# First contribution of each layer written, not added: no clearing of the accumulator tiles

**Trace summary.** The page is one execution under the profiler, slowest core; times in us unless marked ns, Lnnn a source line. Parts: engine busy times, 40 slices in busy tenths (PEclk is TensorE's granted clock), DMA queues, the critical chain, the costliest instruction groups (busy, mean ns, idle before and its releaser), DMA issues.

```text
span 1059.5 us, 16659 instructions
## 1 busy us (share of the span) xinstructions
PE 973.7 (92%) x5894; PEld 857.5 (81%) x5894; DVE 802.2 (76%) x1785; ACT 417.0 (39%) x1025; POOL 450.3 (43%) x633
## 2 busy tenths in 40 slices
PE   5799949999995689999999999999999999999876
PEld 4677737777774679999999999999999999999655
DVE  5767886855657887787787787787788778787676
ACT  5132265233332434334334434344334433433553
POOL 6965244111104743433443443443443343575552
PEclk9999978999998899999999999999999999999898
DMA  9421101111100301011011011011011010010002
GB/s 351 155 76 48 34 26 60 61 61 61 71 1 28 132 2 60 2 40 61 1 41 60 2 41 60 2 41 61 1 41 55 7 41 26 6 61 31 1 1 80
DMA packets 12043, 52.67 MB, mean 50 GB/s; under 512 B 1712, under 2 KB 2096, under 8 KB 8880
## 3 DMA queue, kind: packets, MB, share of 16 engines
q1 hardware_dynamic: 11952, 51.47, 13.6%
HBM read 49.37 MB, written 2.10 MB: 49 GB/s over the span
## 4 chain that ended last, share of the span: by engine, by line
PE 79%; DVE 11%; POOL 5%; issue 3%; ACT 2%; DMA 0%; DVEq 0%; ACTq 0%; POOLq 0%
PE bank L1172 19%; PE bank L1174 19%; PE bank L1173 19%; PE bank L1277 5%; PE bank L1278 5%; PE bank L1402 4%; PE bank L1442 3%; PE bank L1283 2%; PE bank L1284 2%; DVE stats L796 2%; DVE stats L811 1%; POOL probs L598 1%; DVE xn_lo L832 1%; DVE sq_lo L887 1%; DVE acc L869 1%
## 5 line engine op out<-in xcount | busy, mean ns | idle before, releaser
L598 POOL TENSOR_SCALAR probs<-probs,row_inv 128x128 f32<-128x128 f32 (+1 forms) x256 | 104.3, 429 | 137.1 <-DVE row_inv L1145 137.1
L736 ACT ACTIVATE probs<-probs,neg_max 128x128 f32<-128x128 f32 (+1 forms) x256 | 113.6, 445 | 98.0 <-DVE neg_max L1055 98.0
L557 POOL TENSOR_TENSOR qT<-q_by_cos,q_by_sin 128x512 f32<-128x512 f32 x64 | 82.5, 1289 | 157.4 <-DVE q_by_sin L1026 157.4
L1021 DVE TENSOR_TENSOR q_by_cos<-bank,cos_sin_T 128x512 f32<-128x512 f32 x64 | 44.2, 691 | 66.1 <-PE bank L1174 61.9
L1026 DVE TENSOR_TENSOR q_by_sin<-bank,cos_sin_T 64x512 f32<-64x512 f32 x128 | 88.2, 689 | 4.0
L722 ACT ACTIVATE pT_hi<-bank 128x512 fp32r<-128x512 f32 x96 | 57.3, 598 | 72.6 <-PE bank L1402 72.6
L1047 DVE CUSTOM_DVE_ANT_0 probs<-bank,masks 128x128 f32<-128x128 f32 (+1 forms) x256 | 77.9, 350 | 1.5 <-PE bank L1442 0.5
L1030 DVE TENSOR_TENSOR pT_lo<-bank,pT_hi 128x512 fp32r<-128x512 f32 x96 | 65.4, 682 | 15.3 <-ACT pT_hi L722 12.2
L1172 PE MATMUL bank<-xn_hi,qkv_even_hi 128*128 128x256 f32 x256 | 74.9, 292 | 0.0
L1172 PE MATMUL bank<-xn_hi,qkv_odd_hi 128*128 128x256 f32 x256 | 74.3, 290 | 0.0
L1174 PE MATMUL bank<-xn_hi,qkv_even_lo 128*128 128x256 f32 x256 | 72.3, 282 | 0.0
(11 more groups left out here) (182 smaller groups left out, 3299.7 us busy)
## 6 DMA issues: line engine op xcount, KB each, us to landing
f_raw<-f_w SPq DMA_DIRECT2D x14, 768.0 KB, 4.2
wo_raw<-a_wo SPq DMA_DIRECT2D x8, 1024.0 KB, 5.3
qkv_even_raw<-l_qkv SPq DMA_DIRECT2D x4, 1536.0 KB, 6.3
qkv_odd_raw<-l_qkv SPq DMA_DIRECT2D x4, 1536.0 KB, 6.3
lwo_even_raw<-l_wo SPq DMA_DIRECT2D x4, 1024.0 KB, 5.1
lwo_odd_raw<-l_wo SPq DMA_DIRECT2D x4, 1024.0 KB, 4.9
a_raw<-a_w SPq DMA_DIRECT2D x8, 320.0 KB, 2.9
x<-x_in SPq DMA_DIRECT2D x8, 256.0 KB, 4.3
```

Of the source, the lines that this page charges most:

```text
L557: nc.gpsimd.tensor_tensor(qT[:, b % 2, :, 2 * j:2 * j + 2, :].rearrange("p t h c -> p h t c"), q_by_cos[:].rearrange("p (h t c) -> p h t c ...
L598: nc.gpsimd.tensor_scalar(probs[:, c], probs[:, c], row_inv[:, j:j + 1], 1.0, ALU.mult, ALU.mult).then_inc(probs_set, 1)
L736: nc.scalar.activation(probs[:, c], probs[:, c], ACT.Exp, bias=neg_max[:, j:j + 1], scale=SCALE, accum_out=row_sum[:, j:j + 1]).then_inc(e ...
```

**Old kernel.**

- median of three runs: 1064.95 us
- the profiled execution: time, span: 1061.29 us, 1059.5 us
- TensorE (PE) busy: 973.7 us, 92%
- VectorE (DVE) busy: 802.2 us, 76%
- ScalarE (ACT) busy: 417.0 us, 39%
- GpSimd (POOL) busy: 450.3 us, 43%
- chain that ended last: PE 79%, DVE 11%, POOL 5%, issue 3%, ACT 2%
- memsets of `acc` (L446): 24, median 523 ns each
- first use of `acc`, L869 / L976 / L1066: median 741 / 684 / 684 ns each

**Computes.**

```python
x = x + _layernorm(_L0_attn_ref(_layernorm(x), ...))   # linear attention, 8 heads with a memory M, z
x = x + _layernorm(_L0_ffn_ref(_layernorm(x), ...))    # ternary gate/up/down, 1792 hidden units
x = x + _layernorm(_L1_attn_ref(_layernorm(x), ...))   # 32 heads on 8 key/value heads, 4 x 256 tokens, window 128
x = x + _layernorm(_L1_ffn_ref(_layernorm(x), ...))    # dequantized 512 x 512 product plus bias

# linear attention: output = sum over heads of (num / den) @ Wo.T
# ffn:              output = (silu(x @ gate.T) * (x @ up.T)) @ down.T
# window attention: output = sum over heads of (softmax(q k^T) v) @ wo
```

**Patch.** The memsets and the semaphore `acc_zero` with its three waits are gone. In each sublayer's first round VectorE writes `acc` from the PSUM bank with a `tensor_scalar` (times `rden`, or times 1) where it had added to the cleared tile; later rounds are as before.

```diff
-            def clear_acc(k):
-                for t in range(TILES):
-                    pool.wait_ge(xn_turned, k * TILES + t + 1)
-                    nc.gpsimd.memset(acc[:, t, :], 0.0).then_inc(acc_zero, 1)
...
-            clear_acc(0)
             prepare_head(1, 1, True)
...
-            clear_acc(1)
...
             norm(2)
-            clear_acc(2)
...
-                    if not first:
-                        dve.wait_ge(a_acc, 8 * h + t - 7)
+                    if first:
+                        nc.vector.tensor_scalar(acc[:, t, :], bank[4 + t % 4][:, :], rden[:, t:t + 1], None, ALU.mult)\
+                            .then_inc(a_acc, 1)
+                        return
+                    dve.wait_ge(a_acc, 8 * h + t - 7)
...
-                    dve.wait_ge(acc_zero, TILES)
...
-            dve.wait_ge(acc_zero, 2 * TILES)
...
+                    if first:
+                        nc.vector.tensor_scalar(acc[:, t, :], bank[4 + t % 4][:, :], 1.0, None, ALU.mult)\
+                            .then_inc(f_acc, 1)
+                    else:
                         dve.wait_ge(f_acc, 8 * p + t - 7)
...
-                    if isinstance(w, int) and w == 0:
-                        dve.wait_ge(acc_zero, 3 * TILES)
                     dve.wait_ge(l_out, 2 * w + t + 1)
                     r = 2 * ((b - 2) % 4) + t
-                    if not (isinstance(w, int) and w == 0):
-                        dve.wait_ge(l_acc, 2 * w)
+                    if w < 4:
+                        nc.vector.tensor_scalar(acc[:, r, :], bank[6 + t][:, :], 1.0, None, ALU.mult)\
+                            .then_inc(l_acc, 1)
+                        return
+                    dve.wait_ge(l_acc, 2 * w)
```

More of the change, by code:

```diff
@@ L194, in build @@
         xn_lo_set = sem("xn_lo_set")
-        acc_zero = sem("acc_zero")
         a_loaded = [sem(f"a_loaded{s}") for s in range(2)]
@@ L973, in pair @@
                     dve.wait_ge(f_down, 8 * p + t + 1)
-                    if not first:
+                    if first:
+                        nc.vector.tensor_scalar(acc[:, t, :], bank[4 + t % 4][:, :], 1.0, None, ALU.mult)\
+                            .then_inc(f_acc, 1)
+                    else:
                         dve.wait_ge(f_acc, 8 * p + t - 7)
-                    nc.vector.tensor_tensor(acc[:, t, :], bank[4 + t % 4][:, :], acc[:, t, :], ALU.add)\
-                        .then_inc(f_acc, 1)
+                        nc.vector.tensor_tensor(acc[:, t, :], bank[4 + t % 4][:, :], acc[:, t, :], ALU.add)\
+                            .then_inc(f_acc, 1)
                     if t == TILES - 3 and not last:
```

**Outcome.** New time over old: 0.9962, so close to no change.

The changed kernel takes 1061.05 us in the median of 14 runs (1056.08 to 1063.15), the kernel before 1064.85 us (1061.95 to 1067.35): a ratio of 0.9962 with a 95% interval of 0.9949 to 0.9975, or 1064.85 x 0.0038 = 4.0 us less (2.7 to 5.4). The prediction was 1062.6 us in a range of 1059.0 to 1065.5; it gave a gain of over 0.3% a chance of 0.28 and a time within 0.3% one of 0.64. The measured gain is 0.38% (0.25 to 0.51).

The account below looks back on a forecast made before the run. TensorE was taken to bound the kernel nearly everywhere, so only what GpSimd holds up nearby could come back. Terms 0 + 1.5 + 0.8 = 2.3 us took 1064.95 to 1062.6 us, range 1059.0 to 1065.5.

Parts of the forecast that it names:

- The step on the third clearing: Ahead of the window attention's first slot: low parts shrink without GpSimd's additions beside them, TensorE's 2.15 us wait shortens; gain 1.5 us.
- The step on the first clearing: Kernel start, head 1: TensorE's waits of 0.26 us for weights and 0.51 us for a low part go; gain 0.8 us.
- the rival that the prediction named as the way to a slower kernel: GpSimd's work, moved 3.7 us, stretches two or three awaited VectorE operations by 1.1 us; 1066 to 1068 us; slower, chance 0.08.
- The steps on the second clearing and on the writing: Ffn: VectorE held by ScalarE's silu, 1.49 us, not zeros, so free; writing instead of adding mostly off the path: nothing.

**Why the prediction was right, and where its terms were off.**

**The cause.** Of the 4.0 us, 2.7 us (1.5 to 3.7) come from the third clearing, the eight memsets, 3.8 us together, that GpSimd ran ahead of the window attention's first slot. They pushed GpSimd's additions for `qT` and `k_rotated` onto the moment in which VectorE makes the low parts of the next weights, and the two engines held each other up: the low parts took 3.84 us instead of 2.24. Taking out this clearing alone had a ratio of 0.9975 (0.9965 to 0.9986) to the kernel before; keeping it and only moving it behind `k_rotated` gave the same (0.9973, 0.9959 to 0.9986); taking it out and putting other GpSimd additions beside those low parts gave nothing that can be measured (1.0000, 0.9983 to 1.0016). In the eight traces the distance from the last `rstd` of the norm to the first transpose of probabilities sorts the kernels by this alone (the low parts are those of `qkv_odd` and the two of `lwo_even`):

| kernel | low parts, us | distance, us |
|---|---|---|
| before | 2.03 + 1.81 | 31.64 |
| writing alone, all memsets kept | 1.98 + 1.81 | 31.01 |
| first clearing alone out | 2.03 + 1.81 | 31.58 |
| first and second out, third kept | 1.86 + 1.81 | 31.86 |
| third out, other additions beside the low parts | 0.95 + 2.98 | 31.92 |
| third clearing moved behind `k_rotated` | 0.95 + 1.29 | 29.40 |
| third clearing alone out | 0.95 + 1.29 | 29.29 |
| the whole change | 0.95 + 1.29 | 29.34 |

**The step on the third clearing: right in mechanism, too small in the traces.** It said that not the 3.7 us on the chain come back, since VectorE is occupied until 363.0 us anyway, but about 1.5 us, by which the low parts shrink without GpSimd's additions beside them. They shrank by 3.84 - 2.24 = 1.60 us, and from the start of the first low part to the product that waits behind them it took 5.86 us before and 4.24 to 4.25 us in the three kernels in which they no longer meet these additions. Counted from the `rstd` that product came 1.1 to 1.7 us sooner (12.32 us before, 10.58 with the third clearing alone out, 11.18 in the changed kernel). So far the term was right.

What it left out lies behind that product. In the 7 us there TensorE's granted clock was 0.76 in the kernel before (a mean over stretches at 1.2 and at 2.4 GHz; 1.00 is 2.4 GHz throughout), which had waited 2.15 us ahead of it, and 0.76 to 0.79 in three of the four other kernels with waits of 2.15 or 2.69 us; it was 1.00 in the fourth, and 1.00 in all three kernels that waited 0.94 or 1.01 us. From that product to the first scores (the products of q and k) the kernels at the lower clock took 7.06 to 7.37 us, those at 1.00 took 6.55 to 6.56. That the shorter wait kept the clock up is what these eight traces suggest; no run here shows it, as one kernel waited 2.15 us and kept 1.00. From the scores to the first transpose of probabilities the three kernels with short waits took between 0.3 us less and 0.2 us more than the kernel before. Together the term is 2.2 to 2.4 us in the traces and 2.7 us in the timed runs, whose interval of 1.5 to 3.7 begins at the forecast size.

**The step on the first clearing: wrong, as half of the mechanism was left out.** It counted 0.8 us: 0.26 us for weights that came late, and 0.51 us for a low part made beside GpSimd's weight sums, "which now run earlier". Both waits are gone, but the sums now meet other operations of VectorE, for which the sum of the prediction had no term: with this clearing alone taken out, the sum `sq` of head 0 took 2.24 us instead of 0.66 us and TensorE waited 3.31 instead of 1.74 us, and in head 1 this sum and its low part, no longer met, took 0.69 instead of 1.40 and 0.69 instead of 1.68 us. TensorE's granted clock was 0.90 and then 0.67 in the 8 us around and behind the longer wait, where the kernel before had 1.00. The balance over both heads was 28.76 us against 28.60, and the ratio 0.9998 (0.9985 to 1.0011). This is the rival that the prediction named as the way to a slower kernel; it happened, and was paid back one head later. How much of the loss is the clock is open: in the kernel with the first two clearings out it stayed at 1.00, and the same distance was 26.78 us, yet its timed runs show no gain either.

**The steps on the second clearing and on the writing: nothing was forecast, and nothing was measured.** The second clearing was never taken out alone. VectorE's first hidden tile was still released by ScalarE's silu (1.38 us of wait after, 1.49 before), and the kernel with the first two clearings out showed no gain (0.9996, 0.9984 to 1.0009). Writing with all memsets kept had a ratio of 1.0008 (0.9997 to 1.0018); a write takes 688 ns where the addition took 684.

**The sum.** 2.3 us were forecast and 4.0 (2.7 to 5.4) measured, so the forecast lies just short of the interval. The third clearing's 2.7 us and the 0.4 us (from 1.0 slower to 1.7 faster) of the other two parts make 3.1; whether the rest of 0.9 us is real is open, as it is smaller than these intervals. The 0.8 us of the first clearing, which brought nothing, brought the forecast nearer to the measurement than the term with the right mechanism, 1.5 us, would have come alone: that part is luck. The chances leaned the wrong way: the gain of 0.38% fell into the class with 0.28, though its interval reaches back over the limit of 0.3%.

**What to carry to other kernels.**

An operation on the chain is worth its length only if what comes behind it can move up: of 3.73 us on the chain at the start nothing measurable came back, as the work behind it met other operations, and ahead of the window attention the 3.73 us gave 1.6 us by a collision avoided and, in the traces, up to 0.8 us more behind it at a higher clock. When GpSimd's work is moved or taken out, look at which VectorE operations its additions and subtractions will then lie beside. Before rewriting the arithmetic to get rid of a clearing, try moving it: ordered behind the work that others wait for, it cost nothing measurable here (ratio 0.9973 with the clearing moved, 0.9975 without it).

**What the runs showed of the hardware.**

Beside GpSimd's additions VectorE's operations on two SBUF operands took two to over three times as long here: 2.03 instead of 0.95 us for a subtraction of 128x768, 2.24 instead of 0.66 us for the 128x512 sum `sq`. GpSimd suffers as well: in the kernel before the two `k_rotated` additions took 1.18 and 0.90 us beside VectorE's low parts, against 0.46 us each in the kernel with the third clearing out. Beside GpSimd's memsets the low parts took 0.95 and 1.29 us, as with nothing of GpSimd's beside them. The Trainium skill, SBUF — State Buffer, section "Who interferes with whom", states it so: a VectorE instruction with two SBUF inputs contends with a GpSimd instruction that reads SBUF, and not with one that only writes it. The traces agree on both halves, by the numbers just given.

A long wait of TensorE was often, and not always, followed by a lower granted clock: behind waits of 2.15 and 2.69 us it was 0.76 to 0.79 over 7 us in four kernels and 1.00 in a fifth. At the start, waits of 2.67 and 3.31 us were followed by 0.87 and 0.67 from 32 to 36 us, and one of 2.91 us by 1.00. Behind waits of 1.79 us some 10 us after the product named above, the next 4 us were at 0.60 in the changed kernel and at 0.67 with the clearing moved, but at 1.00 with the third clearing alone out and with writing alone. The length of the wait alone does not decide it.
